# Clamping scores on VectorE, a third feed-forward load buffer, and a later gate slice

**Trace summary.** How to read it: one execution, slowest core, us unless ns; L and a number is a source line. 1 busy time by engine, 2 the same in 40 slices (tenths; PEclk the granted TensorE clock), 3 DMA queues, 4 the chain that set the end, 5 groups by cost and what they waited for, 6 DMA issues and landing times.

```text
span 483.6 us, 7117 instructions; the slowest of 8 cores (475.4 to 483.6 us)
## 1 busy us (share of the span) xinstructions
PE 465.8 (96%) x2435; PEld 368.1 (76%) x2435; DVE 357.0 (74%) x573; ACT 330.3 (68%) x577; POOL 316.7 (65%) x200
## 2 busy tenths in 40 slices
PE   3999998999999999999999999998999999999995
PEld 1688886888888888888888788877888888864553
DVE  2699887958695869586867587477867676898952
ACT  3787949877977797779676986689777955221110
POOL 2347647997888888787867987598986866201000
PEclk9999999999999999999999999999999999999999
DMA  7685773797789768967898879976695331089500
GB/s 157 153 259 183 218 212 118 210 276 214 207 227 287 194 175 247 280 183 187 238 295 265 256 213 268 328 235 222 196 329 212 132 130 45 23 239 322 201 0 22
DMA packets 37571, 98.62 MB, mean 204 GB/s; under 512 B 4384, under 2 KB 11168, under 8 KB 36512
## 3 DMA queue, kind: packets, MB, share of 16 engines
q1 hardware_dynamic: 36960, 97.51, 68.2%
q10 hardware_dynamic: 576, 0.66, 0.6%
HBM read 97.82 MB, written 0.33 MB: 203 GB/s over the span
## 4 chain that ended last, share of the span: by engine, by line
PE 64%; issue 11%; DVE 7%; ACT 7%; DMA 6%; POOL 3%; SPq 0%; POOLq 0%; DVEq 0%; ACTq 0%
PE bank L94 13%; PE bank L96 13%; PE bank L95 13%; PE bank L1145 7%; PE bank L1187 5%; PE bank L1107 5%; DMA f_raw<-in_w_ffn 4%; PE bank L1149 4%; DVE conv L650 3%; POOL w_lo L950 1%; PE bank L1165 1%; DMA attn<-in_xT 1%; PE bank L1199 1%; ACT conv L477 1%; POOL f_raw L960 1%
## 5 line engine op out<-in xcount | busy, mean ns | idle before, releaser
L950 POOL TENSOR_TENSOR w_lo<-w_raw,w_hi 128x1024 fp32r<-128x1024 f32 (+1 forms) x71 | 163.5, 2303 | 41.8 <-ACT w_hi L472 41.8
L650 DVE SCALAR_TENSOR_TENSOR conv<-bank,par,conv 128x511 f32<-128x511 f32 (+2 forms) x192 | 143.2, 746 | 10.2 <-ACT conv L477 5.7
L94 PE MATMUL bank<-x_hi,w_hi 128*128 128x512 f32 x284 | 117.9, 415 | 1.1 <-DVE conv L650 1.1
L96 PE MATMUL bank<-x_hi,w_lo 128*128 128x512 f32 x284 | 112.4, 396 | 0.0
L95 PE MATMUL bank<-x_lo,w_hi 128*128 128x512 f32 x284 | 112.0, 394 | 0.0
L700 DVE TENSOR_TENSOR x_tok<-bank,w_tab 128x512 f32<-128x512 f32 x64 | 43.9, 685 | 59.9 <-PE bank L1107 59.9
L960 POOL TENSOR_TENSOR f_raw<-f_raw 128x448 f32<-128x448 f32 x48 | 63.1, 1315 | 30.6 <-DMA f_raw<-in_w_ffn 30.6
L477 ACT ACTIVATE conv<-bank,par 128x512 f32<-128x512 f32 x64 | 49.5, 774 | 40.7 <-PE bank L96 40.1
L472 ACT ACTIVATE w_hi<-w_raw 128x1024 fp32r<-128x1024 f32 (+1 forms) x71 | 71.6, 1008 | 7.9 <-DMA w_raw<-in_w_tiles 7.9
L1145 PEld LDWEIGHTS bank<-x_tok,attn 128*128 128x128 f32 x384 | 52.6, 191 | 19.3 <-issue 13.8
L96 PEld LDWEIGHTS bank<-x_hi,w_lo 128*128 128x128 f32 x284 | 53.3, 188 | 12.5
(11 more groups left out here) (147 smaller groups left out, 748.9 us busy)
## 6 DMA issues: line engine op xcount, KB each, us to landing
w_raw<-in_w_tiles SPq DMA_DIRECT2D x64, 512.0 KB, 6.8
f_raw<-in_w_ffn SPq DMA_DIRECT2D x48, 448.0 KB, 6.3
wo_raw<-in_w_out SPq DMA_DIRECT2D x58, 256.0 KB, 5.0
attn<-cum_rows SPq DMA_DIRECT2D x8, 1024.0 KB, 10.3
w_early<-in_w_ffn SPq DMA_DIRECT2D x4, 896.0 KB, 11.8
attn<-in_w_ffn SPq DMA_DIRECT2D x4, 896.0 KB, 14.8
w_raw<-in_w_tiles SPq DMA_DIRECT2D x8, 256.0 KB, 4.9
wc<-in_w_tiles SPq DMA_DIRECT2D x8, 256.0 KB, 5.1
```

Source lines behind the costliest of these rows:

```text
L94: nc.tensor.matmul(dst, st_hi, mv_hi, start=first, stop=False)
L96: return nc.tensor.matmul(dst, st_lo, mv_hi, start=False, stop=last)
L650: return nc.vector.scalar_tensor_tensor(out=acc, in0=src[:, lo - d:lo - d + n], scalar=scale, in1=acc, op0=ALU.mult, op1=ALU.add)
L950: nc.gpsimd.tensor_tensor(w_lo[t % SPLIT][:, at], w_raw[t % RAW][:, at], w_hi[t % SPLIT][:, at].bitcast(F32), ALU.subtract).then_inc(w_lo_ ...
```

**Timings so far.**

| | before |
|---|---|
| time, median of 3 runs | 484.24 us (482.6 to 550.27) |
| profiled execution: time / span of its slowest core | 485.28 / 483.6 us |
| TensorE busy | 465.8 us (96%) |
| VectorE busy | 357.0 us (74%) |
| ScalarE busy | 330.3 us (68%) |
| GpSimd busy | 316.7 us (65%) |
| granted TensorE clock, all cores | 0.997 to 1.000 |

**Task.**

```python
xc = silu(conv1d(x @ in_proj_w.T, conv_w, conv_b))     # 64 pairs of heads, 8 groups of B and C
L = exp(segsum(dt * A))                                # per head, 128 x 128, masked
Y = (C @ B.T * L) @ (hs * dt) + C @ prev * exp(A_cum) + hs * D
g = Y * silu(gate)                                     # gate: another part of in_proj
x = layernorm(x + rmsnorm_by_group(g) * norm_w @ out_proj_w.T)
W = mean_w + mean(abs(w - mean_w)) * sign(w - mean_w)  # for w1, w2, w3
x = layernorm(x + (silu(x @ W1.T) * (x @ W3.T)) @ W2.T)
```

**Patch.** The clamp of groups 1 to 7 becomes a VectorE instruction, placed behind the taps in the slot in which ScalarE had it. `f_raw` gets a third buffer, laid over the last four-unit burst of `w_early`; difference and distance come one slot later than before, and that burst is loaded at step `SUM_STEP` (66, as before) and not at step 50. For the first pair of every quad, TensorE makes the gate slice at the end of the slot, behind `pair`.

```diff
-F_SLOTS = [i for i in range(FIRST + 1, UNITS) if i + 2 not in EXP_SLOTS and not slot(0) + 2 <= i <= slot(0) + 4][:3 * FU]
-SUM_STEP = F_SLOTS[-1] + 3
+F_SLOTS = [i for i in range(FIRST + 1, UNITS) if i + 3 not in EXP_SLOTS and not slot(0) + 2 <= i <= slot(0) + 4][:3 * FU]
+SUM_STEP = F_SLOTS[-1] + 4
...
+    f_raw.append(w_early[:, EARLY - BURST:EARLY - BURST + 2, :])
...
         def load_f(f):
-            if f >= 2:
-                sp.wait_ge(f_sign, f - 1)
-            sp.dma_start(f_raw[f % 2], w_ffn[f]).then_inc(ld_f[f % 2], 16)
+            if f >= len(f_raw):
+                sp.wait_ge(f_sign, f - len(f_raw) + 1)
+            sp.dma_start(f_raw[f % len(f_raw)], w_ffn[f]).then_inc(ld_f[f % len(f_raw)], 16)
...
-            if i >= UNITS_AT and i % 4 == 0 and (i - UNITS_AT) // 4 < EARLY // BURST:
+            if i >= UNITS_AT and i % 4 == 0 and (i - UNITS_AT) // 4 < EARLY // BURST - 1:
                 load_units((i - UNITS_AT) // 4)
+            if i == SUM_STEP:
+                sp.wait_ge(f_sign, 3 * FU)
+                load_units(EARLY // BURST - 1)
...
         def exp_scores(gi):
             if gi >= 1:
-                act.wait_ge(diff_done, gi)
-                nc.scalar.activation(scores[gi % 2], scores[gi % 2], ACT.Relu).then_inc(clamp_done, 1)
                 act.wait_ge(clamp_done, gi)
...
-            if f_unit(i - 2) is not None:
-                distance(f_unit(i - 2))
+            if f_unit(i - 3) is not None:
+                distance(f_unit(i - 3))
...
+        def clamp(gi):
+            dve.wait_ge(diff_done, gi)
+            nc.vector.tensor_scalar(scores[gi % 2], scores[gi % 2], 0.0, None, ALU.max).then_inc(clamp_done, 1)
...
             if gi is not None and gi >= FIRST:
                 c_taps(gi)
+            gi = scores_at(i, 0)
+            if gi is not None:
+                clamp(gi)
...
-            if f_unit(i - 1) is not None:
-                f_difference(f_unit(i - 1))
+            if f_unit(i - 2) is not None:
+                f_difference(f_unit(i - 2))
...
+        def late_gate(i):
+            return FIRST <= i < UNITS and SEQ[i] >= G and (SEQ[i] - G) % QP == 0
...
-                else:
+                elif not late_gate(i):
                     gate_slice(SEQ[i] - G)
...
             if j is not None:
                 pair(j)
+            if late_gate(i):
+                gate_slice(SEQ[i] - G)
```

More of the change, by code:

```diff
@@ L164, in build_all @@
     f_raw2 = sb("f_raw", [P, 2 * 2 * FN])
-    f_raw = [f_raw2[:, i * 2 * FN:(i + 1) * 2 * FN].rearrange("p (t n) -> p t n", t=2) for i in range(2)]
     dist, dist3, coeff = sb("dist", [P, 3 * FU]), sb("dist3", [P, 3]), sb("coeff", [P, 3])
@@ L168, in build_all @@
     w_early = sb("w_early", [P, EARLY, FN])
+    f_raw = [f_raw2[:, i * 2 * FN:(i + 1) * 2 * FN].rearrange("p (t n) -> p t n", t=2) for i in range(2)]
+    f_raw.append(w_early[:, EARLY - BURST:EARLY - BURST + 2, :])
     with ExitStack() as first:
@@ L197, in build_all @@
     ld_wc = [sem(f"ld_wc{i}") for i in range(RAW)]
-    ld_f = [sem(f"ld_f{i}") for i in range(2)]
+    ld_f = [sem(f"ld_f{i}") for i in range(len(f_raw))]
     ld_cum = [sem(f"ld_cum{i}") for i in range(2)]
@@ L537, in distance @@
             act.wait_ge(f_diff, f + 1)
-            nc.scalar.activation(f_raw[f % 2][:, 1, :], f_raw[f % 2][:, 0, :], ACT.Abs,
+            nc.scalar.activation(f_raw[f % len(f_raw)][:, 1, :], f_raw[f % len(f_raw)][:, 0, :], ACT.Abs,
                                  accum_out=dist[:, f:f + 1]).then_inc(f_abs, 1)
-            nc.scalar.activation(sgn[:, f, :], f_raw[f % 2][:, 0, :], ACT.Sign, saturate=False).then_inc(f_sign, 1)
+            nc.scalar.activation(sgn[:, f, :], f_raw[f % len(f_raw)][:, 0, :], ACT.Sign, saturate=False).then_inc(f_sign, 1)
         for k in range(0, KD, 2):
@@ L958, in f_difference @@
         def f_difference(f):
-            pool.wait_ge(ld_f[f % 2], 16 * (f // 2 + 1))
-            nc.gpsimd.tensor_tensor(f_raw[f % 2][:, 0, :], f_raw[f % 2][:, 0, :], f_raw[f % 2][:, 1, :],
+            pool.wait_ge(ld_f[f % len(f_raw)], 16 * (f // len(f_raw) + 1))
+            nc.gpsimd.tensor_tensor(f_raw[f % len(f_raw)][:, 0, :], f_raw[f % len(f_raw)][:, 0, :], f_raw[f % len(f_raw)][:, 1, :],
                                     ALU.subtract).then_inc(f_diff, 1)
```

**Predicted.** TensorE was taken to bound the kernel, with about 5 us of 484 reachable; later exponentials against the late gate slice and fewer feed-forward load waits summed to about 3.5 us less: 480.5 us, range 476.5 to 485.5 us.

**Effect.** New time over old: 1.0451, so slower.

The changed kernel took 504.64 us (median of 4 runs, 504.08 to 506.59) against 484.09 us for the kernel before (now of 4 runs): a ratio of 1.0451, with a 95% interval of 1.0415 to 1.0488. It is slower by 20.6 us between the medians; the ratio, taken over fast runs alone and so without one run before of 550.27 us, makes it 22 us. The profiled runs are 18.8 us apart. The granted clock is 0.994 to 1.000 on all cores (0.997 to 1.000 before). The profiled core shows one dip, to a mean of 0.53 and 0.62 in the two stretches from 84 to 88 us, worth an estimated 1.7 us by these numbers; a core at 1.000 throughout still took 501.2 us, so the clock is a small part of it at most.

A forecast was written before the change was run, and what follows sets the result against it.

The forecast's parts named there:

- The forecast's sum, 3.5 us less: Whole program: later exponentials set against the late gate slice and third buffer, about 3.5 us less; program's end untouched.
- That TensorE bounds the loop and only its idle time can be won: Pair loop: TensorE busy almost without a break; reachable gain about 5 us of 484.
- the two stalls named in the forecast: Large stalls at 276 and 330 us, put down to GpSimd's waits for feed-forward loads, should go.
- GpSimd's waits for the feed-forward loads: GpSimd's 30.6 us of waiting, which held up ScalarE, mostly goes, as the third buffer gives each load one more slot.
- That seven passes of 2,048 columns take an estimated 1.3 to 2.5 us each on VectorE: Moved clamps behind VectorE's taps: estimated from two passes over 256 columns taking 0.62 us together; 1.91 us each on ScalarE.
- That the exponential would start 1 to 3 us later: Group change at 266 us: old clamp ended at 268.09, taps at 268.81 us, so the exponential starts 1 to 3 us later.
- That the late gate slice, an estimated 1.6 us of room, covers this: Group changes: the late slice gives the gate's eviction the rest of a slot, 1.6 us, against the later exponential.
- The way to the other side: Seven group changes: ScalarE waits for VectorE's clamp, gate and taps 2 us later each, 491 us; over 2% slower: 0.04.

**Why the prediction was wrong.**

The clamp's move to VectorE is the main cause: with the clamp alone put back on ScalarE, and the other two parts of the change kept, the kernel ran at 0.9974 of the time before (0.993 to 1.0018), where the whole change ran at 1.0451. In the profiled runs the last slot of the loop opened 18.7 us later than before with the whole change, and 1.9 us earlier with the clamp put back: 20.6 us for the move. The forecast's sum, 3.5 us less, had nothing against seven later exponentials, because it held the late gate slice to cover them; this term is where it failed most.

Within that move the larger part is the clamp's meeting with GpSimd: when GpSimd's long subtraction was merely held back until the clamp was over, the ratio fell to 1.0122. The rest, 1.2%, was not taken apart. The same clamp one slot earlier ran at 1.0043, so the place behind the taps has a share in it; holding GpSimd back, 10.5 us in all, may have another, and VectorE's weighing of the scores, which took 3.81 us in that run and 2.28 us where the clamp alone was moved, a third.

- **That TensorE bounds the loop and only its idle time can be won** was right. The forecast gain, 3.5 us, was of the order of what the other two parts can give, but is not shown: with the clamp on ScalarE the runs were 0.26% faster, within their interval. In the profiled core the two stalls named in the forecast did go (0.7 us in the stretch around 276 us and 2.3 us in that around 330 us), and so did GpSimd's waits for the feed-forward loads.
- **That seven passes of 2,048 columns take an estimated 1.3 to 2.5 us each on VectorE** is the first step that failed. For the work alone the estimate was a little high: 1.22 us undisturbed. In its place the clamp took 3.2 us, seven times out of seven on every one of the eight cores (3.18 to 3.23 us), since GpSimd's subtraction of 2.38 us had started 0.22 to 0.28 us before it, and the clamp ended 1.07 to 1.10 us after that had ended. The meeting is not chance: both instructions follow from VectorE's same read of the sums, GpSimd through its two gate products, VectorE through token scaling and taps. The forecast took the duration from the kernel's tail, where GpSimd is idle, and did not ask what GpSimd does at the new place. Where the clamp came first it was the other way round: with the clamp alone moved it started 0.11 us ahead of the subtraction at one change on one core, and there the clamp took 1.24 us and the subtraction 3.40 us. The Trainium skill, SBUF — State Buffer, section Who interferes with whom, says that a one-input VectorE operation in a two-port mode and a GpSimd operation block each other fully, the one that starts first holding the shared ports for its whole instruction; by that rule this clamp ends about one undisturbed pass after GpSimd, and the trace agrees, with 1.08 us from GpSimd's end to the clamp's.
- **That the exponential would start 1 to 3 us later** held at the group change it was worked out for and was too little at others. There the exponential had started 0.58 us after VectorE's taps ended (269.39 against 268.81 us) and in the changed kernel 3.15 us after (285.26 against 282.11 us): 2.6 us later against the taps, as at two more of the seven. At the other four it had started 0.9 to 1.0 us before they ended (168.67 against 169.62 us), so that the move cost it 4.1 us (178.91 against 175.74 us now). With GpSimd held back, these were 0.6 and 2.1 us.
- **That the late gate slice, an estimated 1.6 us of room, covers this** is the second step that failed, and the one that the sum hung on; no run shows that room by itself. TensorE still waited for the gate at all seven changes, 8.4 us in all, where it had waited 2.4 us before. And the gate was not the only thing behind the exponential: ScalarE's in-order queue also holds the next taps' start and the next weight split, which GpSimd and VectorE need for the two slots that follow. These later waits, which the forecast did not count, make up more than half of some 2.7 us per group change (18.8 us in seven): at the change at 176 us TensorE falls back 0.9 us at the gate and 2.4 us in the slots behind it. The late slice seems to have helped: with the clamp alone moved, and slice and feed-forward steps in their old place, weight loads waited 23.5 us for the gate and not 9.4 us.
- **The way to the other side** was named rightly in its mechanism, ScalarE waiting in order for VectorE's clamp, but was sized at 1 us per group change and 491 us, where the runs show 2.7 us and 504.64 us. It deserved more than a small chance: rows in the forecast already had the old clamp ending before the taps did (268.09 against 268.81 us), so the move could only bring the exponential later.

Still open is how much the moved clamp would cost by itself at full clock: the one profiled run of it had a granted clock of 0.920 to 0.977.

**What to carry to other kernels.**

Before work is moved to an engine with idle time, look up what that engine does just ahead of the new place and who waits in order behind the result: here 1.2 us of work on VectorE, behind the taps and a wait for GpSimd, put 2.6 to 4.1 us in front of an exponential that seven group changes hang on. Take an elementwise duration on VectorE from a place where GpSimd is as busy as it will be at the new one, or look at the GpSimd instruction running there. If a VectorE instruction has one constant duration in the trace that is too long for its work, and GpSimd's next one is too long as well, hold one of them back for a run: it costs one wait, and it separates work from waiting.

**What the runs showed of the hardware.**

- A tensor-scalar pass over 128x2048 in float32, from and to SBUF, took 1.22 us on VectorE undisturbed and 3.22 us beside a GpSimd subtraction of 2.38 us; the GpSimd instruction behind that took 2.15 us where its median is 1.16 us. The two did not share: they took turns, and the waiting is booked as busy time of both. In the changed kernel GpSimd's subtraction always started first. In these rows, of one core with the clamp alone moved, the clamp did, and GpSimd waited:

```profile
127.01 1.24 DVE L677 TENSOR_SCALAR attn<-attn 128x2048 f32<-128x2048 f32 x1
127.12 3.40 POOL L955 TENSOR_TENSOR w_lo<-w_raw,w_hi 128x1024 fp32r<-128x1024 f32 x1
```

- The undisturbed pass took 1.22 us, where VectorE's two-input subtraction of the same shape took 2.28 us at its fastest. The Trainium skill, VectorE: DVE Perf Modes, section Mode 2×_2P — use both read ports for one tensor, says that a one-input float32 operation can stream its two halves through both read ports at once; the trace agrees, with about half the time for the pass that reads one tensor.
- With the clamp alone moved, one core's granted clock fell at the first group change, after TensorE had stood for 2 us, and was back at 1.00 behind it. On the changed kernel's slowest core it fell so at the first change too, from 84 to 88 us, while another core, with TensorE busy 7.46 of the 10 us from 80 us on, kept 1.00. The first three rows are the one core, the last two the other (length, busy us and instructions of each engine, clock, DMA share, GB/s); 0.50 is the lower of the two levels, 1.2 and 2.4 GHz:

```profile
80.00:82.00 2.00, 0.00 (x0) 0.00 (x0) 1.46 (x2) 1.97 (x3) 1.20 (x2) 0.88 0.43 137
...
84.00:86.00 2.00, 2.00 (x11) 2.00 (x10) 0.00 (x0) 2.00 (x6) 2.00 (x1) 0.50 0.00 0
...
90.00:130.00 40.00, 40.00 (x223) 33.44 (x222) 30.24 (x47) 25.68 (x45) 31.81 (x20) 1.00 0.75 216
...
82.00:84.00 2.00, 0.16 (x1) 0.16 (x2) 1.93 (x3) 1.99 (x3) 0.00 (x0) 1.00 0.00 0
84.00:86.00 2.00, 2.00 (x8) 1.61 (x9) 0.23 (x1) 2.00 (x5) 0.67 (x1) 0.53 0.00 0
```

- The slowest core of the run with the clamp alone moved shows something else as well: there the clock had a mean of 0.81 also where TensorE was busy without a break.

```profile
110.00:130.00 20.00, 20.00 (x98) 16.71 (x96) 12.05 (x21) 12.74 (x26) 12.35 (x9) 0.81 0.58 207
```

  What brought this, no run here tells.
